# Splitting a PSUM subtraction by bank, and letting TensorE's transposes follow it bank by bank

## What was changed

DVE's subtraction of 1024 columns becomes two subtractions of 512 columns, one for each PSUM bank, and each counts on `lo_ready`. PE's turn waits for the first count before it writes the first bank, and for the second count before its fifth transpose, which is the first into the second bank. The product with the turned values waits for both counts.

```diff
 def lower_turn(n, s):
     dve.wait_ge(hi_ready, n + 1)
-    nc.vector.tensor_tensor(p_lo[:, s % 4, :], turned_probs, p_hi[:, s % 4, :], ALU.subtract)\
-      .then_inc(lo_ready, 1)
+    for b in range(STEP):
+        c = slice(b * CHUNK, (b + 1) * CHUNK)
+        nc.vector.tensor_tensor(p_lo[:, s % 4, c], turned_probs[:, c], p_hi[:, s % 4, c], ALU.subtract)\
+          .then_inc(lo_ready, 1)
...
 def turn(n, s, unit, h):
     i = s % TURNS
     pe.wait_ge(probs_turn, unit + 1)
-    wait(pe, lo_ready, n)
     for b in range(STEP * BLOCKS):
+        if b % BLOCKS == 0:
+            wait(pe, lo_ready, STEP * (n - 1) + b // BLOCKS + 1)
         c = slice(i * WIDTH + b * P, i * WIDTH + (b + 1) * P)
         last = nc.tensor.transpose(turned_probs[:, b * P:(b + 1) * P], rows[:, h, c], ident[:, :])
     last.then_inc(turned, 1)
...
 def attend_turned(n, s, unit, tile, h):
     i = s % TURNS
-    pe.wait_ge(lo_ready, n + 1)
+    pe.wait_ge(lo_ready, STEP * (n + 1))
```

## What the kernel has to compute

```python
# x (4096, 128) f32, adj (4096, 4096) i32; N = 4096, HEADS = 2, DH = DV = 64
q = (x @ Wq).reshape(N, HEADS, DH)
k = (x @ Wk).reshape(N, HEADS, DH)
v = (x @ Wv).reshape(N, HEADS, DV)
scores = jnp.einsum('nhd,mhd->hnm', q * SCALE, k)
scores = jnp.where(adj[None, :, :] > 0, scores, NEG_INF)
attn = jax.nn.softmax(scores, axis=-1)
sat = jnp.einsum('hnm,mhd->nhd', attn, v).reshape(N, V_DIM)
out = jnp.concatenate([sat[:2048] @ weightr, sat[2048:] @ weightd], axis=0) + bias
out = jax.nn.leaky_relu(out, negative_slope=0.01)
return _layernorm(x + out, axis=-1)
```

## Where the time went without the edit

| what | value |
|---|---|
| median of 3 runs | 621.98 us |
| profiled execution, its own time | 622.41 us |
| span of the profile | 619.9 us |
| mean granted PE clock | 0.989 |
| PE busy | 587.5 us (95%) |
| DVE busy | 554.6 us (89%) |
| ACT busy | 463.8 us (75%) |
| GpSimd (POOL) busy | 453.5 us (73%) |
| DVE busy in 300 to 400 us | 95.17 of 100 us |

### Its profile

How to read it: one execution, slowest core, us unless ns; L and a number is a source line. 1 busy time by engine, 2 the same in 40 slices (tenths; PEclk the granted TensorE clock), 3 DMA queues, 4 the chain that set the end, 5 groups by cost and what they waited for, 6 DMA issues and landing times.

```text
span 619.9 us, 18266 instructions
## 1 busy us (share of the span) xinstructions
PE 587.5 (95%) x6530; PEld 431.9 (70%) x6530; DVE 554.6 (89%) x1022; ACT 463.8 (75%) x599; POOL 453.5 (73%) x294
## 2 busy tenths in 40 slices
PE   6988999999999999999999999999999999999973
PEld 4454777777777777677777777777777777777762
DVE  4789899999999999999999999999999999999942
ACT  4556777877778787878777787878787787878771
POOL 1026877887778777887778777887788777887761
PEclk9988999999999999999999999999999999999997
DMA  8999999999999999999999999999999999999662
GB/s 182 211 216 204 178 183 168 192 189 196 185 175 183 182 187 183 180 188 191 183 175 183 185 191 176 183 188 190 183 173 183 191 187 176 184 188 189 126 120 56
DMA packets 285249, 111.39 MB, mean 180 GB/s; under 512 B 266800, under 2 KB 275760, under 8 KB 284720
## 3 DMA queue, kind: packets, MB, share of 16 engines
q1 hardware_dynamic: 276448, 77.61, 65.8%
q0 software_dynamic: 8784, 33.56, 34.9%
HBM read 69.73 MB, written 2.10 MB: 116 GB/s over the span
## 4 chain that ended last, share of the span: by engine, by line
issue 38%; DVE 24%; PE 12%; DMA 11%; ACT 8%; POOL 3%; DVEq 2%; SPq 1%; POOLq 1%; ACTq 0%
DVE rows L499 12%; DMA dt_parts<-d_parts 6%; ACT rows L391 5%; DVE mask L486 4%; PE ps L665 4%; DVE p_lo L510 3%; DMA q_lo<-dt_parts 2%; PE ps L681 2%; PE ps L675 2%; POOL d_parts L307 2%; ACT p_hi L397 2%; DVE maxes L499 1%; DMA mask<-in_adj_dram 1%; PE ps L682 1%; DMA x_rows<-in_x_dram 1%
## 5 line engine op out<-in xcount | busy, mean ns | idle before, releaser
L499 DVE CUSTOM_DVE_ANT_0 rows<-ps,mask 128x1024 f32<-128x1024 f32 x256 | 307.4, 1219 | 29.7 <-PE ps L675 15.8
L391 ACT ACTIVATE rows<-rows,shift,exp_scale 128x2048 f32<-128x2048 f32 x128 | 268.8, 2100 | 0.0
L307 POOL TENSOR_TENSOR d_parts<-rows,d_parts 128x2048 f16<-128x2048 f32 x64 | 262.2, 4097 | 1.7
L302 POOL CAST d_parts<-rows 128x2048 f16<-128x2048 f32 x64 | 121.0, 1891 | 120.3 <-ACT rows L391 107.4
L397 ACT CAST p_hi<-ps 128x1024 f16<-128x1024 f32 x128 | 128.4, 1003 | 53.1 <-PE ps L675 53.1
L510 DVE TENSOR_TENSOR p_lo<-ps,p_hi 128x1024 f16<-128x1024 f32 x128 | 156.2, 1220 | 7.6 <-ACT p_hi L397 7.5
L665 PE MATMUL ps<-k_split,q_hi 128*128 128x512 f16 x512 | 154.4, 384 | 5.8 <-DVE maxes L499 4.4
L665 PE MATMUL ps<-k_split,q_lo 128*128 128x512 f16 x512 | 153.7, 382 | 0.0
L675 PEld LDWEIGHTS ps<-ident,rows 128*128 128x128 f32 x1024 | 113.6, 141 | 49.0 <-DVE p_lo L510 25.2
L675 PE MATMUL ps<-ident,rows 128*128 128x128 f32 x1024 | 136.3, 276 | 7.4 <-ACT rows L391 2.6
L681 PE MATMUL ps<-v_split,p_hi 128*128 128x128 f16 x1024 | 103.9, 220 | 0.8 <-DVE active L525 0.8
(11 more groups left out here) (65 smaller groups left out, 411.7 us busy)
## 6 DMA issues: line engine op xcount, KB each, us to landing
x_cols<-in_adj_dram POOLq DMA_DIRECT2D x58, 512.0 KB, 7.0
mask<-in_adj_dram POOLq DMA_DIRECT2D x3, 1024.0 KB, 9.1
x_rows<-in_x_dram SPq DMA_DIRECT2D x4, 512.0 KB, 5.8
out_dram<-normed SPq DMA_DIRECT2D x32, 64.0 KB, 5.9
q_hi<-dt_parts SPq DMA_DIRECT2D x4, 256.0 KB, 11.5
q_lo<-dt_parts SPq DMA_DIRECT2D x4, 256.0 KB, 13.6
dt_parts<-d_parts SPq DMA_TRANSPOSE x64, 8.7
q_hi<-dt_parts SPq DMA_DIRECT2D x4, 192.0 KB, 5.2
```

What stands on the lines that cost most here:

```text
L302: nc.gpsimd.tensor_copy(d_parts[:, h, 0, :], rows[:, h, SEND_COLS]).then_inc(send_hi_ready, 1)
L307: nc.gpsimd.tensor_tensor(d_parts[:, h, 1, :], rows[:, h, SEND_COLS], d_parts[:, h, 0, :], ALU.subtract)\
L391: nc.scalar.activation(rows[:, h, c], rows[:, h, c], ACT.Exp, bias=shift[:, h:h + 1], scale=exp_scale[:, :], accum_out=sums[:, par, h, par ...
L499: nc.vector.tensor_tensor_reduce(out=rows[:, h, c], in0=wide_scores(par), in1=mask[:, tile_par, c], scale=1.0, scalar=2 * MASKED, op0=ALU. ...
```

## Expected

The prediction took DVE to bound the kernel where the change acts. It summed 621.98 + 10.2 for added instructions - 2.6 given back = 629.6 us, and predicted 629.5 us, with a range of 624.5 to 632.5 us.

## On the chip

The edit cost 1.1% of the run time.

The changed kernel takes 628.89 us, the median of 12 runs (627.36 to 631.28), against 621.8 us for the kernel before in 12 runs beside it. The ratio is 1.0111, with a 95% interval of 1.0092 to 1.0131: slower by 1.1%, some 7 us. The span of the profile grew from 619.9 to 625.9 us.

A forecast was written before the change was run, and what follows sets the result against it.

The forecast's parts named there:

- DVE bounds the kernel there: Where the change acts, between 300 and 400 us, DVE was said to be busy for 95.17 of 100 us.
- PE's earlier turn is worth little: PE's turn may start about 0.6 us earlier, which matters only where DVE later waits for PE.
- 15.8 us of waits for PE's turns: Strongest opposing case: all of DVE's waits for turns are real and an earlier turn ends them, giving 616.4 us.
- the cost of the loop going round: DVE's 0.76 us late start at 330.77 us, once in a pass, was read as loop cost, not waiting for PE.
- The price of an added instruction: Fixed cost on DVE of one instruction, estimated at 0.08 us from the times of L519 and L510.
- all 128 subtractions, 10.2 us: On DVE, the split adds one instruction to each of 128 subtractions at 0.08 us, 10.2 us in all.
- 0.1 us in each of 16 passes: Time given back in the loop by PE's earlier turn, part of 2.6 us in all.
- 1 us at the end: About 1 us given back where DVE has run out of masks, part of 2.6 us in all.

## Looking back

### Why the prediction was right, and where its sizes were off

**The main cause.** The change makes the kernel slower by 7 us (628.89 against 621.8 us) because DVE sets the pace of the main loop, and each subtraction became two DVE instructions. From its start to the next instruction the subtraction takes 1.20 us as two halves where it took 1.13 us as one. A pass of the loop with 8 subtractions grew from 34.93 to 35.50 us. With all of the change in place, but 32 of each half's 512 columns left out of the subtraction so that both together took 1.13 us again, a pass took 34.96 us and the kernel 622.26 us, a ratio of 1.0014 (0.9978 to 1.0051) to the kernel before.

**That DVE bounds the kernel there was right.** Between two starts of a pass DVE was busy for 33.05 of 34.93 us before the change, and the idle times ahead of its instructions add up to 1.65 us in such a pass of every kernel measured. PE's modelled busy time in the same pass was higher, 34.66 us, and yet PE had slack: with the two halves kept and PE made to wait for both, its weight loads waited 34.1 us in all for the subtraction instead of 9.4 us, with the pass at 35.50 us either way.

**That PE's earlier turn is worth little was right.** The trace before charged DVE with 15.8 us of waits for PE's turns, and if those had been real the kernel would have become faster, by the prediction's sum to 616.4 us. The prediction took most of them for the cost of the loop going round, from one gap: the turn had ended 0.73 us before DVE started. After the change the turn ended 1.24 us before, the gap stayed at 0.76 us, and only its name changed from PE to "issue". With the two halves kept and PE made to wait for both, the gap was 0.76 us again and the kernel took 630.68 us, a ratio of 1.013 (1.0081 to 1.0178), where the full change gave 1.0114 (1.0058 to 1.0171) on the same chip. PE passed what it had gained on to another wait for DVE: its weight loads for the scores waited 19.9 us for `mask_max` in the changed kernel and 6.2 us before. The prediction didn't name that wait.

**The price of an added instruction was a little too high.** The prediction took 0.08 us from two instructions of different kinds that stood side by side, 128 columns in 0.21 us and 1024 in 1.13 us. Measured over the eight subtractions of a pass, from each start to DVE's next: 9.09 us as single instructions, 9.60 us as two halves each, 10.63 us as four quarters each (a kernel that took 641.4 us), so 0.06 us for each added instruction both times. The pass grew by 0.57 us, 0.07 us for each of 8, because 0.08 us came in at one other place in it; why isn't shown, and with quarters it was gone again. A start-to-start distance read to 0.01 us leaves room for a fixed cost 0.02 us too high. The Trainium skill, "Vector Engine (DVE) Microarchitecture Reference", section 5.2 on measured stream behaviour on trn2, states 1.0417 ns for a column and about 75 ns for an instruction, measured on streams of integers unless stated. The trace agrees on the column, (1.13 - 0.21) us / 896 = 1.03 ns; an instruction added to this subtraction cost somewhat less, 64 ns.

**Not all passes pay, and nothing is given back in the loop.** The prediction charged all 128 subtractions, 10.2 us, and gave back 0.1 us in each of 16 passes and 1 us at the end. DVE's starts of passes divide the span in three:

| profile | before the first gap of this kind | 11 passes | from there to the end | span |
|---|---|---|---|---|
| kernel before | 156.08 | 540.40 - 156.08 = 384.32 | 79.5 | 619.9 |
| changed kernel | 155.88 | 546.43 - 155.88 = 390.55 | 79.5 | 625.9 |
| changed kernel, a second profile | 158.30 | 548.79 - 158.30 = 390.49 | 79.5 | 628.3 |
| halves, PE waits for both | 156.73 | 547.20 - 156.73 = 390.47 | 79.9 | 627.1 |
| halves of 480 columns | 155.20 | 539.79 - 155.20 = 384.59 | 79.2 | 619.0 |
| quarters, PE waits for all | 157.07 | 557.98 - 157.07 = 400.91 | 81.1 | 639.1 |

The middle part alone grew by 390.55 - 384.32 = 6.23 us, all of the 6.0 us by which the span grew. The first part holds the set-up and three passes, 24 subtractions, and the last part two passes, 16 subtractions; with quarters the 72 and 48 added instructions there would cost 4.3 and 2.9 us at 0.06 us, and these parts grew by 1.0 and 1.6 us. I read this as added work that falls where DVE stands idle anyway: in the kernel before it waited there 1.58, 2.09 and 2.78 us for ACT's cast ahead of three of the last subtractions. The early start does show there: the second of these waits was 1.59 us in the changed kernel and 2.09 us again with the halves kept and PE waiting for both, and the last part took 79.5 and 79.9 us. So about the 1 us that the prediction gave back at the end came back (16 added instructions, and the last part no longer than before), half of it or less by the early start. How much the first part gives back isn't settled, since it took 155.88 us in one profile of the changed kernel and 158.30 us in another.

So the cost was put at 10.2 us, where 128 subtractions at 0.57 / 8 us make 9.1 us. Given back were 2.6 us by the prediction; the medians leave 9.1 - 7.1 = 2.0 us, the spans of one execution each 9.1 - 6.0 = 3.1 us, none of it in the loop. The forecast was 629.5 us, and 628.89 us were measured. That they lie so close is in part luck: the 1.6 us that the loop was to give back and didn't stood against a cost that was 1.1 us too high.

### What to carry to other kernels

Splitting an instruction so that its consumer can start sooner is a trade of the producer's time for the consumer's waiting: here it cost the producer about 0.06 us for each added instruction, and as the producer sets the pace of this loop, that was nearly the whole effect there. A wait in the trace counts as a gain only if its length depends on the engine it names: look at when that engine's work really ended against the waiter's start, and whether the gap comes once in each pass of a loop. Cut one pass of the loop out by a row that recurs and compare its length between two kernels; it showed 0.57 us in a pass where the whole kernel's interval was 2.4 us wide (0.0039 x 622 us).

### What the runs showed of the hardware that had not been expected

- In the main loop DVE stood idle for 0.76 to 0.80 us each time its loop began again, with the turn that it waits for done 0.73, 0.96 or 1.24 us before its start (the kernel before, the halves with a late turn at 332.22 + 1.06 us against 334.24 us, the changed kernel). The chain of waits of the kernel before has pieces of DVE's own queue at the line of the loop inside that gap, between 329.96 and 330.37 us, and more of them at other lines up to 330.64 us; what each of them does isn't shown. That the gap is the cost of going round the loop is read from this and from its constant length; no run changed the loop itself.
- A DVE instruction starts before the record of the one ahead of it has ended: the single subtraction lasted 1.22 us by its record, and the next instruction started 1.13 us after it; the 512-column halves last 0.683 us each and together take 1.20 us. The Trainium skill, "VectorE: DVE Perf Modes", section "The DRAIN you can't avoid", says that the next operation waits until the pipe is empty, but also that one that is not held starts earlier, and the trace agrees with the latter. The Trainium skill, on the same page in the section "Rules for kernel authors", says "Minimize op *count*, not sems". On the count the runs agree: with PE waiting for all pieces in both, the kernel took 641.4 us with four quarters for each subtraction and 630.68 us with two halves.
- Modelled PE busy time of 34.66 us in a pass of 34.93 us did not mean that PE was the limit; the pass grew by 0.57 us when DVE got more instructions and stayed within 0.03 us when DVE's time was given back, and DVE's busy time was the lower one, 33.05 us.
- Each added DVE instruction lengthened the subtraction from start to next start by the same 0.064 us, from one to two pieces (0.51 us for 8) and from two to four (1.03 us for 16), though by their records the pieces overlap.
